# Node mean of a routing stage: normed rows on ScalarE, sum over 25 tiles on TensorE

## What was changed

In the routing block the statistics are taken in batches of five tiles. For each batch ScalarE takes the root, VectorE the reciprocal and a shift (minus mean over deviation), and ScalarE writes the normed rows as scale times x plus shift. TensorE adds up all 25 tiles in two PSUM banks, one column each, with two matmuls a tile against a column of ones, and against a column that is zero past node 3125 for the last tile. The last tile of XN is no longer zeroed there. In two earlier blocks the statistics and their aggregation now count on one semaphore in place of two, with the same waits in number.

```diff
@@ -2002,10 +1999,17 @@
             brs = sb(st, "brs", [1, E1])
             part = sb(st, "part", [P, D])
             ones_col = sb(st, "ones_col", [P, 1])
+            mask = sb(st, "mask", [P, 1])
             mean = sb(st, "mean", [P, DC])
             row = [sb(st, f"row{j}", [1, E1]) for j in range(4)]
             one = [sb(st, f"one{j}", [1, 1]) for j in range(8)]
             pair = sb(st, "pair", [1, 2])
+            NB = NT // NORM
+            BY_PE = 25
+            shift = sb(st, "shift", [P, NT])
+            s_bs = sem(st, "row_stats")
+            s_sh = sem(st, "shift_ready")
+            s_xn = sem(st, "xn_ready")
             s_w = sem(st, "weights")
             s_dv = sem(st, "dve_done")
             s_pe = sem(st, "pe_done")
@@ -2023,20 +2027,36 @@
             @block.vector
             def _(dve):
                 done = Done(dve, s_dv)
-                norm_stats(dve, done, X, roots)
-                with dve.Fori(0, NT // NORM) as i:
-                    for k in range(NORM):
-                        normalised(dve, XN[:, cols(i * NORM + k, D)], X, i * NORM + k).then_inc(s_dv, 1)
-                done.n += NT
-                dve.wait_ge(s_dv, done.n)
-
-                done(dve.tensor_scalar(part[:, 0:1], node_id[:, NT - 1:NT], float(N), None, ALU.is_lt))
-                done(dve.tensor_scalar(XN[:, (NT - 1) * D:], XN[:, (NT - 1) * D:], part[:, 0:1], None, ALU.mult))
+                asked, given = roots
+
+                def measure(b):
+                    for n in range(b * NORM, (b + 1) * NORM):
+                        dve.bn_stats(stats[:, cols(n, 6)], X[:, cols(n, D)]).then_inc(s_bs, 1)
+                    dve.wait_ge(s_bs, (2 * b + 1) * NORM)
+                    for n in range(b * NORM, (b + 1) * NORM):
+                        dve.bn_aggr(mv[:, n * 2:n * 2 + 2], stats[:, n * 6:n * 6 + 6]).then_inc(s_bs, 1)
+                    dve.wait_ge(s_bs, (2 * b + 2) * NORM)
+                    dve.tensor_scalar(rstd[:, b * NORM:(b + 1) * NORM], mv[:, b * 2 * NORM + 1:(b + 1) * 2 * NORM:2],
+                                      LN_EPS, None, ALU.add).then_inc(asked, 1)
+
+                def shifts(b):
+                    at = slice(b * NORM, (b + 1) * NORM)
+                    dve.wait_ge(given, b + 1)
+                    done(dve.reciprocal(rstd[:, at], rstd[:, at]))
+                    dve.scalar_tensor_tensor(shift[:, at], mv[:, b * 2 * NORM:(b + 1) * 2 * NORM:2], -1.0, rstd[:, at],
+                                             ALU.mult, ALU.mult).then_inc(s_sh, 1)
+
                 done(dve.memset(ones_col[:], 1.0))
-                done(dve.tensor_reduce(part[:], XN[:].rearrange("p (t d) -> p d t", d=D), AX.X, ALU.add))
+                done(dve.tensor_scalar(mask[:], node_id[:, NT - 1:NT], float(N), None, ALU.is_lt))
+                measure(0)
+                for b in range(NB):
+                    if b + 1 < NB:
+                        measure(b + 1)
+                    shifts(b)
                 dve.sem_inc(s_go, 1)
                 dve.wait_ge(s_pe, 1)
-                done(dve.tensor_scalar(mean[:], psum[0][:, 0:DC], 1.0 / N, None, ALU.mult))
+                for c in range(DC):
+                    done(dve.tensor_scalar(mean[:, c:c + 1], psum[3 + c][:, 0:1], 1.0 / N, None, ALU.mult))
                 dve.sem_inc(s_go, 1)
                 dve.wait_ge(s_pe, 2)
                 a, b, c, d = (r[:] for r in row)
@@ -2080,7 +2100,21 @@
 
             @block.scalar
             def _(act):
-                take_roots(act, roots)
+                asked, given = roots
+
+                def root(b):
+                    r = rstd[:, b * NORM:(b + 1) * NORM]
+                    act.wait_ge(asked, b + 1)
+                    act.activation(r, r, ACT.Sqrt).then_inc(given, 1)
+
+                root(0)
+                for b in range(NB):
+                    if b + 1 < NB:
+                        root(b + 1)
+                    act.wait_ge(s_sh, b + 1)
+                    for n in range(b * NORM, (b + 1) * NORM):
+                        act.activation(XN[:, cols(n, D)], X[:, cols(n, D)], ACT.Identity, bias=shift[:, n:n + 1],
+                                       scale=rstd[:, n:n + 1]).then_inc(s_xn, 1)
                 act.wait_ge(s_a, 1)
                 act.activation(row[1][:], row[1][:], ACT.Exp).then_inc(s_ab, 1)
                 act.wait_ge(s_a, 2)
@@ -2091,10 +2125,13 @@
             @block.tensor
             def _(pe):
                 pe.wait_ge(s_w, 32)
+                for n in range(BY_PE):
+                    pe.wait_ge(s_xn, n + 1)
+                    for c in range(DC):
+                        mm = pe.matmul(psum[3 + c][:, 0:1], XN[:, n * D + c * P:n * D + (c + 1) * P],
+                                       mask[:] if n == NT - 1 else ones_col[:], start=(n == 0), stop=(n == NT - 1))
+                mm.then_inc(s_pe, 1)
                 pe.wait_ge(s_go, 1)
-                for c in range(DC):
-                    mm = pe.matmul(psum[0][:, c:c + 1], part[:, c * P:(c + 1) * P], ones_col[:], start=True, stop=True)
-                mm.then_inc(s_pe, 1)
                 pe.wait_ge(s_go, 2)
                 for c in range(DC):
                     pe.matmul(psum[1][0:1, 0:E1], mean[:, c:c + 1], wrs[:, c * E1:(c + 1) * E1], start=(c == 0), stop=False)
```

More of the change, by code:

```diff
@@ L677, in program @@
             s_bs = sem(st, "row_stats")
-            s_ag = sem(st, "row_aggregates")
             roots = root_sems(st)
@@ L713, in measure @@
                         dve.bn_stats(stats[:, cols(n, 6)], X[:, cols(n, D)]).then_inc(s_bs, 1)
-                    dve.wait_ge(s_bs, (b + 1) * NORM)
+                    dve.wait_ge(s_bs, (2 * b + 1) * NORM)
                     for n in range(b * NORM, (b + 1) * NORM):
-                        dve.bn_aggr(mv[:, n * 2:n * 2 + 2], stats[:, n * 6:n * 6 + 6]).then_inc(s_ag, 1)
-                    dve.wait_ge(s_ag, (b + 1) * NORM)
+                        dve.bn_aggr(mv[:, n * 2:n * 2 + 2], stats[:, n * 6:n * 6 + 6]).then_inc(s_bs, 1)
+                    dve.wait_ge(s_bs, (2 * b + 2) * NORM)
                     dve.tensor_scalar(rstd[:, b * NORM:(b + 1) * NORM], mv[:, b * 2 * NORM + 1:(b + 1) * 2 * NORM:2],
@@ L1138, in program @@
             s_ys = sem(st, "y_stats")
-            s_ya = sem(st, "y_aggregated")
             s_yv = sem(st, "y_variance_ready")
@@ L1144, in program @@
             s_xs = sem(st, "x_stats")
-            s_xa = sem(st, "x_aggregated")
             s_xv = sem(st, "x_variance_ready")
@@ L1210, in attend, with variance @@
                     dve.sem_inc(s_wx, 1)
-                def variance(mv_, rstd_, stats_, b, stat, aggregated, asked):
-                    dve.wait_ge(stat, NORM * (b + 1))
+                def variance(mv_, rstd_, stats_, b, stat, asked):
+                    dve.wait_ge(stat, NORM * (2 * b + 1))
                     for n in range(b * NORM, (b + 1) * NORM):
-                        dve.bn_aggr(mv_[:, n * 2:n * 2 + 2], stats_[:, n * 6:n * 6 + 6]).then_inc(aggregated, 1)
-                    dve.wait_ge(aggregated, NORM * (b + 1))
+                        dve.bn_aggr(mv_[:, n * 2:n * 2 + 2], stats_[:, n * 6:n * 6 + 6]).then_inc(stat, 1)
+                    dve.wait_ge(stat, NORM * (2 * b + 2))
                     dve.tensor_scalar(rstd_[:, b * NORM:(b + 1) * NORM],
@@ L1233, in mix_batch @@
                         dve.bn_stats(stats_y[:, cols(n, 6)], y[n % SY][:]).then_inc(s_ys, 1)
-                    variance(mv_y, rstd_y, stats_y, b, s_ys, s_ya, s_yv)
+                    variance(mv_y, rstd_y, stats_y, b, s_ys, s_yv)
                 def second(n):
@@ L1258, in onto_x @@
                         dve.bn_stats(stats_x[:, cols(n, 6)], X[:, cols(n, D)]).then_inc(s_xs, 1)
-                    variance(mv_x, rstd_x, stats_x, b, s_xs, s_xa, s_xv)
+                    variance(mv_x, rstd_x, stats_x, b, s_xs, s_xv)
                 def shifts(b):
@@ L2035, in _ @@
-                done(dve.memset(ones_col[:], 1.0))
-                done(dve.tensor_reduce(part[:], XN[:].rearrange("p (t d) -> p d t", d=D), AX.X, ALU.add))
+                asked, given = roots
+                def measure(b):
+                    for n in range(b * NORM, (b + 1) * NORM):
+                        dve.bn_stats(stats[:, cols(n, 6)], X[:, cols(n, D)]).then_inc(s_bs, 1)
+                    dve.wait_ge(s_bs, (2 * b + 1) * NORM)
+                    for n in range(b * NORM, (b + 1) * NORM):
+                        dve.bn_aggr(mv[:, n * 2:n * 2 + 2], stats[:, n * 6:n * 6 + 6]).then_inc(s_bs, 1)
+                    dve.wait_ge(s_bs, (2 * b + 2) * NORM)
+                    dve.tensor_scalar(rstd[:, b * NORM:(b + 1) * NORM], mv[:, b * 2 * NORM + 1:(b + 1) * 2 * NORM:2],
+                                      LN_EPS, None, ALU.add).then_inc(asked, 1)
```

## What the kernel has to compute

```python
x = x + _L1_ffn_ref(_layernorm(x, axis=-1)[None], ...)[0]

def _L1_ffn_ref(x, Wr, br, W1, b1, W2, b2, gamma, beta):   # x: (1, 3125, 256)
    ...
    logits = jnp.mean(x, axis=1) @ Wr + br                 # (1, 8)
    routing_weights = jax.nn.softmax(logits, axis=-1)
    ...
    top_w, top_i = jax.lax.top_k(rw_tok, K)                # the same 2 experts for all rows
    ...
    out = _layer_norm(out + x, gamma, beta)
```

## Baseline

| what | value |
|---|---|
| time, median of 3 | 2029.95 us (2029.85 to 2036.54) |
| profiled execution, its span | 2030.59 us, 2028.9 us |
| PE, DVE, ACT, POOL busy | 64%, 52%, 28%, 43% of the span |
| 1751 to 1780 us: PE, DVE, ACT busy | 0.00, 25.82, 9.38 us |
| 1780 to 1811 us: PE, DVE, ACT busy | 0.07, 29.80, 1.94 us |
| granted TensorE clock, 1751 to 1824 us | 0.50 |
| granted TensorE clock, 1848 to 1996 us | 1.00 |

### One profiled run, no edit

The page is one execution under the profiler, slowest core; times in us unless marked ns, Lnnn a source line. Parts: engine busy times, 40 slices in busy tenths (PEclk is TensorE's granted clock), DMA queues, the critical chain, the costliest instruction groups (busy, mean ns, idle before and its releaser), DMA issues. The chain is left out here.

```text
span 2028.9 us, 28910 instructions
## 1 busy us (share of the span) xinstructions
PE 1307.0 (64%) x6822; PEld 1077.1 (53%) x6823; DVE 1060.1 (52%) x3270; ACT 562.1 (28%) x1538; POOL 880.4 (43%) x1009
## 2 busy tenths in 40 slices
PE   0652555656556435999990747777777786109996
PEld 0221444444444433888880546766766675108996
DVE  4887222222222655443335747877878887772226
ACT  0110000000000115222220525555545555403333
POOL 0004777777777001222217367767767771000000
PEclk9885776776776555999995768989989998659998
DMA  3002333333333373111115355545545551001001
GB/s 89 26 26 77 106 104 105 105 104 106 104 106 104 98 269 103 57 57 58 59 52 153 110 145 155 161 142 157 157 138 154 159 154 57 0 6 47 0 0 63
DMA packets 107128, 196.38 MB, mean 97 GB/s; under 512 B 21050, under 2 KB 61109, under 8 KB 106968
## 3 DMA queue, kind: packets, MB, share of 16 engines
q0 software_dynamic: 42816, 117.78, 20.5%
q1 hardware_dynamic: 51832, 60.09, 9.3%
q10 hardware_dynamic: 12320, 16.78, 2.4%
HBM read 171.72 MB, written 22.85 MB: 96 GB/s over the span
## 5 line engine op out<-in xcount | busy, mean ns | idle before, releaser
L448 PE MATMUL banks<-G,S 128*128 128x257 f32 (+1 forms) x1568 | 496.9, 486 | 326.9 <-DMA G<-t_neigh,src_i 181.9
L448 PEld LDWEIGHTS banks<-G,S 128*128 128x128 f32 x1568 | 380.8, 249 | 432.7 <-issue 264.9
L420 POOL DMA_INDIRECT G<-t_neigh,src_i x392 | 372.7, 951 | 287.3 <-ACTq L460 168.1
L420 POOL DMA_INDIRECT G<-t_gat,src_i x392 | 373.0, 951 | 170.1 <-issue 114.2
L456 DVE SCALAR_TENSOR_TENSOR acc<-banks,turn_low,acc 128x257 f32 (+1 forms) x98 | 47.7, 487 | 374.4 <-PE banks L448 368.6
L848 ACT ACTIVATE rstd<-rstd 128x5 f32<-128x5 f32 x5 | 1.0, 209 | 543.6 <-DVE rstd L718 543.6
L2166 POOL COPY xin_g<-XN 128x256 f32 (+1 forms) x25 | 10.3, 416 | 292.9 <-PE banks L2177 156.3
L1049 ACT ACTIVATE hT_f<-banks,B1T 128x128 f32<-128x128 f32 x232 | 72.7, 364 | 205.7 <-PE banks L1000 205.7
L1520 ACT ACTIVATE S<-iota,dst_code 128x128 f32<-128x128 f32 x392 | 119.1, 386 | 0.0
L980 POOL COPY ti<-token 128x1 int32 x58 | 10.8, 187 | 247.5 <-DVE xT_f L1073 147.1
L1000 PE MATMUL banks<-xT_f,w_of 128*128 128x128 f32 x928 | 116.5, 280 | 0.6 <-DVE xT_f L1073 0.6
(11 more groups left out here) (351 smaller groups left out, 2132.7 us busy)
## 6 DMA issues: line engine op xcount, KB each, us to landing
W<-in_L_ffn_w ACTq DMA_DIRECT2D x2, 8192.0 KB, 37.3
srow<-t_slot SPq DMA_DIRECT2D x49, 256.0 KB, 4.0
drowb<-t_rel SPq DMA_DIRECT2D x49, 256.0 KB, 3.4
t_moe<-yout SPq DMA_DIRECT2D x58, 128.0 KB, 1.7
G<-t_neigh,src_i POOLq DMA_INDIRECT x392, 2.7
G<-t_gat,src_i POOLq DMA_INDIRECT x392
t_gat<-HL SPq DMA_DIRECT2D x25, 130.0 KB, 2.0
t_neigh<-HS SPq DMA_DIRECT2D x25, 128.0 KB, 1.7
```

Of the source, the lines that this page charges most:

```text
L420: pool.indirect_dma_start(into[s][:, k * pitch:k * pitch + width], None, table, bass.IndirectOffsetOnAxis(ap=src_i[:, g * GT + k:g * GT + ...
L448: mm = pe.matmul(bank[:, 0:width], S[:, k * P:(k + 1) * P], rows_[:, k * width:(k + 1) * width], start=(k == 0), stop=(k == GT - 1))
```

## On the chip

Change in run time: -0.26%.

| | before | changed |
|---|---|---|
| time, median of 19 runs each | 2031.65 us | 2026.97 us |
| ratio, 95% interval | | 0.9974, 0.9967 to 0.9981 |
| profiled execution, its span | 2030.59 us, 2028.9 us | 2030.18 us, 2028.5 us |
| granted clock, mean over the span | 0.821 | 0.822 |

The ratio takes 0.26% off: 5.3 us, by its interval 3.9 to 6.7 us; the two medians lie 4.7 us apart. The kernel before measured 1.7 us more here than the 2029.95 us of its first three runs. The two profiled spans show only 0.4 us of the gain, because the code ahead of the block took 4.4 us longer in this execution. So the block is read from its own start. The issue of the routing weights by the queue of SyncE is the first thing it does in every kernel, and the mean of the nodes is the first thing behind the sum.

The account below looks back on a forecast made before the run. TensorE was taken to set the pace: 25 tiles x 4 x 0.18 us is 18.2 us, ending 7.6 us earlier; the mean gives back 0.2 us. So 2029.95 - 7.4 = 2022.6 us, range 2018.5 to 2027.0 us.

Parts of the forecast that it names:

- everything behind the sum moves with it: After the routing block's sum: softmaxes, choice of experts and weight load wait for it, so each microsecond saved comes off the end.
- TensorE sets the pace, not ScalarE or VectorE: In the sum over tiles: TensorE needs 18.2 us; ScalarE about 0.5 us a tile, VectorE about 2.7 us a batch.
- the clock stays at its low level: During TensorE's sum passes: granted clock expected at 0.50 (1.2 GHz), as in the earlier stage with 16-column matmuls.
- the cost of a pass: In TensorE's sum: 0.18 us per pass with its weight load, four passes a tile, 18.2 us for 25 tiles.
- The case with a tile at 0.93 us: In TensorE's sum: four passes cost 0.93 us as the old loads; sum ends near 1809.3 us, time 2027.5 us; not likely.
- how far the fast clock would bring it: At 2.4 GHz VectorE and ScalarE set the pace; sum ends near 1799 us, time 2017 us; not held likely.
- The mean in two operations: Behind the sum: the mean, now two operations, gives back 0.2 us of the 7.6 us gain.
- the 4.86 us of the earlier block: Earlier stage with batches of five: first normed tile starts 4.86 us after the first statistic; basis for TensorE's start.
- 1.2 us: Ahead of TensorE's first pass: new shift, one ScalarE tile and two small operations add about 1.2 us; start near 1786.0 us.

## Review

### Why the prediction was right or wrong

**The number, and the luck in it.** Forecast were 2022.6 us, with a range of 2018.5 to 2027.0 us, and measured 2026.97 us, a hair inside the upper bound. Of the 4.4 us between forecast and time, 1.7 us are the kernel before, which the forecast took at 2029.95 us from three runs and which measured 2031.65 us over 19; the other 2.7 us are gain that did not come (7.4 us forecast, 4.7 us between the medians, 5.3 us by the ratio). The mechanism below was right and one of its terms too small; that the time still fell inside the range is in part luck.

**The outcome.** The main cause of the measured 5.3 us (ratio 0.9974) is that VectorE's reduction of 10.85 us, which stood behind all 25 normed tiles, became 100 passes of TensorE, each with its own weight load, that run beside the statistics and the rows, now taken in batches of five. Those passes last 21.4 us and are now themselves the longest thing in the block. The block, up to the mean of the nodes, went from 32.82 us to 27.67 us, and 4.85 us of the difference reach the last result of the routing, the weights by which the two experts are mixed. Of those 27.67 us, 6.14 us lie ahead of the first pass and 21.5 us are the passes and their tail. That the passes set the length is shown by the run in which TensorE added up only every second tile: the block fell to 19.39 us, with ScalarE and VectorE doing the same work as in the changed kernel. "The block" is here the stretch from the issue of the routing weights to the mean.

**Right: everything behind the sum moves with it.** The forecast held that the routing and the expert weights wait for the sum. The mean starts 5.15 us sooner after the block's start, the last result of the routing 4.85 us, and from the block's start to the end of the span it is 4.8 us less (244.9 us against 249.8 us).

**Right: TensorE sets the pace, not ScalarE or VectorE.** ScalarE wrote five tiles in 2.57 us and had all 25 done 9.3 us before the sum was (1801.85 us against 1811.19 us); VectorE waited 13.93 us. With the rows put back on VectorE, and the batches and the sum on TensorE kept, the kernel took 2025.86 us (ratio 0.9976 against 0.9974) and its block was 0.39 us shorter. So moving the rows to ScalarE gave nothing beside the sum on TensorE. With the sum left as one reduction on VectorE, the batches and the rows on ScalarE together were worth 2.05 us of the block (2026.65 us, ratio 0.9984, 0.9969 to 0.9999).

What no run shows is the sum on TensorE without the batches of five. The kernel before has its first normed tile 11.64 us after the block's start (1790.77 us less 1779.13 us). With the 21.4 us of passes behind it, the mean could not start before 33 us, against 32.82 us in the kernel before. By this estimate the early start of the passes, at 6.14 us, is what makes the change pay, and the passes alone would have gained nothing.

**Right: the clock stays at its low level.** The forecast took it from an earlier block whose passes against 16 columns, with transposes among them, ran at a granted clock of 0.50 all the time. In the changed kernel it stayed at 0.50 through 21.4 us of loads without a gap. This low clock was costly: with the ones widened to 128 columns the clock rose to 1.00 after 6.1 us of passes, a load fell from 0.213 us to 0.11 us, the block to 20.96 us and the kernel to 2017.94 us (ratio 0.9941). The Trainium skill, "TensorE: Matmul & The Clock Gate", section "The HAM clock gate", says that the engine starts throttled and that activity releases it. The rise in the wide run agrees with that. The narrow passes, 21.4 us of loads without a gap, did not raise it, and there the measurement decides.

**Wrong in size: the cost of a pass.** The forecast put a pass at 0.18 us, 18.2 us for the 100, and the gain at 7.4 us. It measured 0.213 us, and from the first pass to the mean 21.5 us, which is 3.2 us more than the forecast had there; TensorE started 0.7 us earlier than forecast (6.14 us after the issue of the routing weights, not 6.87 us), so 2.5 us of the 7.4 us were missing, and 4.9 us are left. The 0.18 us came from counting 22 loads in 4.00 us of the earlier block. That count takes in transposes, one of whose loads starts only 0.07 us after the load ahead of it, and loads cut at the edges of the stretch: six loads of one tile take 1.18 us (704.89 to 706.07 us below), 0.197 us each. The narrow passes by themselves stood one view further. This is a tile of that block in the timeline of the kernel before, with gw the 16-column passes and ident the transposes:

```profile
704.89 0.37 PEld L885 LDWEIGHTS banks<-ident,xn_b 128*128 128x128 f32 x1
...
705.14 0.22 PEld L886 LDWEIGHTS banks<-ident,xn_b 128*128 128x128 f32 x1
...
705.35 0.98 PEld L894 LDWEIGHTS banks<-gw,xT_b 128*128 128x128 f32 x4
...
706.07 0.37 PEld L885 LDWEIGHTS banks<-ident,xn_b 128*128 128x128 f32 x1
```

Four loads take 0.98 us and one is 0.33 us long (the median of the 100 of this line), so the starts are (0.98 - 0.33) / 3 = 0.217 us apart, and the four of the old sum (0.93 us) give 0.20 us in the same way. The form of operation that the change adds was in the trace with its price; the mean over a stretch hid it behind others. The case with a tile at 0.93 us, 2027.5 us, was named in the forecast and held unlikely; the tile measured 0.85 us, nearer to it than to the forecast's 0.73 us.

**Wrong as a condition: how far the fast clock would bring it.** The forecast put 2017 us on a raised clock, with VectorE and ScalarE then setting the pace. The widened run took 2017.94 us, but in it TensorE still ended 2.2 us behind ScalarE (1798.8 us against 1796.6 us), after a first 6.1 us at the low clock. The figure fits, the reason only in part.

**Small terms.** The mean in two operations was forecast to give back 0.2 us; it is 0.19 us longer and starts the next load 0.26 us later. The forecast counted from a row of 24 statistics at 1779.85 us; that row was cut by the edge of the stretch, and the first of the 25 began at 1779.50 us. From the first statistic to the first pass it took 5.77 us (1783.93 to 1789.70 us), 0.91 us more than the 4.86 us of the earlier block and not 1.2 us. These two are most of the 0.7 us by which TensorE started early.

### What to carry to other kernels

Price a new use of TensorE by its weight loads: a float32 sum over rows with the data as stationary operand pays two passes for each 128x128 square, 0.213 us each at the low clock, alike with 1 and with 128 columns moved. A change that shares work among three engines gains up to the slowest of them; the rows on ScalarE were hidden behind TensorE from the start, which a run with them back on VectorE shows. Take the duration of an operation from rows that hold only its form, not from a count over a stretch with others among them.

### What the runs showed of the hardware

- A float32 weight load of 128x128 with its matmul comes every 0.213 us at 1.2 GHz with 1 column moved, every 0.21 us there with 128 columns, and every 0.11 us at 2.4 GHz with 128 columns. The Trainium skill, "TensorE: Matmul & The Clock Gate", section "LDWEIGHTS (loading the stationary operand)", puts a load at its columns over 1.2 GHz, which for 128 gives an estimate of 107 ns. For float32 at the low clock the traces show twice that from one load to the next, and the measurement decides.
- 100 passes against one column, back to back for 21.4 us, left the granted clock at 0.50. The same passes against 128 columns raised it after 6.1 us and made the kernel 0.33% faster than the changed one by the ratios (0.9941 against 0.9974). Which property of the passes the clock answers to isn't settled by these two runs.
- Single executions of the same code ahead of the block differ by up to 9 us: the block's first issue lies at 1774.46 to 1783.56 us in the five traces of kernels with the same code there, and at 1779.13 us in the kernel before. A difference of 5 us is read from the block's own start, not from the end of a span.
